# A graph network's first node update: groups of 500 nodes in three overlapped steps

## What was changed

The stage works on groups of four windows (six groups, and a seventh of one window). The three products of a group have 500 columns each. Working tiles and PSUM banks are double, and TensorE's program turns group i, makes the products of group i - 1 and the product back of group i - 2 in each step. The hardware loops are gone; the seven groups are written out. h is transposed straight from `H`, without ScalarE's copy into `st`. The counts of all windows are added and turned once; VectorE spreads them into `spread_counts`, where row k holds window k's counts in that window's columns and zeros elsewhere, and `b2U` has 25 equal rows. The add of c2 to X stands behind the first two groups' sums and the spread.

```diff
...
-        b2U = keep("b2U", [1, D])
+        b2U = keep("b2U", [NW, D])
...
-                    act.copy(b2U[:, :], bank(1, 1, D, 3 * D))
+                    act.copy(b2U[:, :], bank(1, NW, D, 3 * D))
...
-                            nc.tensor.matmul(bank(1, 1, D, 3 * D), b2col[:, :], U1b[:, :], start=True, stop=True).then_inc(turned, 1)
+                            nc.tensor.matmul(bank(1, NW, D, 3 * D), b2col[:, :].broadcast_to([D, NW]), U1b[:, :], start=True, stop=True).then_inc(turned, 1)
...
         edge_pass("mlp", tab_p, None, off_d, "layer0")
         with stage("update0") as (sb, sem):
...
+            FOUR = 4
+            quads = [(w, min(FOUR, NW - w)) for w in range(0, NW, FOUR)]
+            agg = sb("agg", [WN, 2, FOUR, D])
+            aT, hT, uT = (sb(n, [D, 2, FOUR * WN]) for n in ("aT", "hT", "uT"))
+            counts = sb("counts", [WN, NW])
+            spread_counts = sb("spread_counts", [NW, NW, WN])
+            counted, counts_turned, counts_spread = sem("counted"), sem("counts_turned"), sem("counts_spread")
+            agg_ready, turned, a_out, h_out = sem("agg_ready"), sem("turned"), sem("a_out"), sem("h_out")
             mixed1, relu_out, mixed0, added = sem("mixed1"), sem("relu_out"), sem("mixed0"), sem("added")
...
+            biased, keyed, deg_kept = sem("biased"), sem("keyed"), sem("deg_kept")
+            COUNTS = bank(7, NW, WN)
+            def free_after(eng, sem_, i):
+                if i >= 2:
+                    eng.wait_ge(sem_, i - 1)
             with nc.Block() as block:
                 @block.vector
                 def _(dve):
                     v = nc.vector
+                    def add_halves(i):
+                        w, n = quads[i]
+                        free_after(dve, turned, i)
+                        v.tensor_tensor(agg[:, i % 2, 0:n, :], accw[0][:, w:w + n, 0:D], accw[1][:, w:w + n, 0:D],
+                                        ALU.add).then_inc(agg_ready, 1)
+                    v.tensor_tensor(counts[:, :], accw[0][:, :, D + 1], accw[1][:, :, D + 1], ALU.add).then_inc(counted, 1)
+                    add_halves(0)
+                    add_halves(1)
+                    dve.wait_ge(counts_turned, 1)
+                    v.tensor_tensor(spread_counts[:, :, :], COUNTS.unsqueeze(1).broadcast_to([NW, NW, WN]),
+                                    ident[0:NW, 0:NW].unsqueeze(2).broadcast_to([NW, NW, WN]), ALU.mult).then_inc(counts_spread, 1)
+                    v.tensor_tensor(X[:, :, :], X[:, :, :], over_nodes(vecs[:, 7, :]), ALU.add).then_inc(biased, 1)
+                    v.tensor_tensor(deg, accw[0][:, :, D], accw[1][:, :, D], ALU.add).then_inc(deg_kept, 1)
                     v.tensor_scalar(dmeta[:, 0:T, 3], dmeta[:, 0:T, 1], float(P), lane[:, 0:1], ALU.mult, ALU.add).then_inc(keyed, 1)
...
+                    dve.wait_ge(biased, 1)
+                    for i, (w, n) in enumerate(quads):
+                        if i + 2 < len(quads):
+                            add_halves(i + 2)
+                        dve.wait_ge(mixed0, i + 1)
+                        v.tensor_tensor(X[:, w:w + n, :], X[:, w:w + n, :],
+                                        bank(6 + i % 2, WN, n * D).rearrange("p (w d) -> p w d", w=n), ALU.add).then_inc(added, 1)
                 @block.scalar
                 def _(act):
...
+                    def evacuate(i):
+                        n = quads[i][1]
+                        act.wait_ge(turned, i + 1)
+                        free_after(act, mixed1, i)
+                        act.copy(hT[:, i % 2, 0:n * WN], bank(2 + i % 2, D, n * WN)).then_inc(h_out, 1)
+                        act.copy(aT[:, i % 2, 0:n * WN], bank(i % 2, D, n * WN)).then_inc(a_out, 1)
+                    def relu_out_of_psum(i):
+                        n = quads[i][1]
+                        act.wait_ge(mixed1, i + 1)
+                        free_after(act, mixed0, i)
+                        nc.scalar.activation(uT[:, i % 2, 0:n * WN], bank(4 + i % 2, D, n * WN), ACT.Relu,
+                                             bias=c1col[:, 0:1]).then_inc(relu_out, 1)
+                    for i in range(len(quads)):
+                        evacuate(i)
+                        if i >= 1:
+                            relu_out_of_psum(i - 1)
+                    relu_out_of_psum(len(quads) - 1)
                 @block.tensor
                 def _(pe):
...
+                    def turn_rows(i):
+                        w, n = quads[i]
+                        free_after(pe, h_out, i)
+                        for k in range(n):
+                            nc.tensor.transpose(bank(2 + i % 2, D, WN, k * WN), H[:, w + k, :], ident[0:WN, 0:WN])
+                        pe.wait_ge(agg_ready, i + 1)
+                        free_after(pe, a_out, i)
+                        for k in range(n):
+                            last = nc.tensor.transpose(bank(i % 2, D, WN, k * WN), agg[:, i % 2, k, :], ident[0:WN, 0:WN])
                         last.then_inc(turned, 1)
...
+                    def mix_rows(i):
+                        w, n = quads[i]
+                        o = bank(4 + i % 2, D, n * WN)
+                        pe.wait_ge(h_out, i + 1)
+                        free_after(pe, relu_out, i)
+                        nc.tensor.matmul(o, U1a[:, :], hT[:, i % 2, 0:n * WN], start=True, stop=False)
+                        pe.wait_ge(a_out, i + 1)
+                        nc.tensor.matmul(o, W2U[:, :], aT[:, i % 2, 0:n * WN], start=False, stop=False)
+                        if i == 0:
+                            pe.wait_ge(counts_spread, 1)
+                        nc.tensor.matmul(o, b2U[:, :], spread_counts[:, w:w + n, :].rearrange("k w n -> k (w n)"),
+                                         start=False, stop=True).then_inc(mixed1, 1)
+                    def mix_back(i):
+                        n = quads[i][1]
+                        pe.wait_ge(relu_out, i + 1)
+                        free_after(pe, added, i)
+                        for k in range(n):
+                            last = nc.tensor.matmul(bank(6 + i % 2, WN, D, k * D), uT[:, i % 2, k * WN:(k + 1) * WN], U2s[:, :],
+                                                    start=True, stop=True)
                         last.then_inc(mixed0, 1)
+                    pe.wait_ge(counted, 1)
+                    nc.tensor.transpose(COUNTS, counts[:, :], ident[0:WN, 0:WN]).then_inc(counts_turned, 1)
+                    for i in range(len(quads) + 2):
+                        if i < len(quads):
+                            turn_rows(i)
+                        if 1 <= i <= len(quads):
+                            mix_rows(i - 1)
+                        if i >= 2:
+                            mix_back(i - 2)
         def second_norm(dve, link, squared, rooted):
```

More of the change, by code:

```diff
@@ L1264, in program @@
         with stage("update0") as (sb, sem):
[L1267 to L1272, removed]
-            mixed1, relu_out, mixed0, added = sem("mixed1"), sem("relu_out"), sem("mixed0"), sem("added")
-            keyed, deg_kept = sem("keyed"), sem("deg_kept")
+            FOUR = 4
[6 more added lines that the diff above has]
+            agg_ready, turned, a_out, h_out = sem("agg_ready"), sem("turned"), sem("a_out"), sem("h_out")
+            mixed1, relu_out, mixed0, added = sem("mixed1"), sem("relu_out"), sem("mixed0"), sem("added")
+            biased, keyed, deg_kept = sem("biased"), sem("keyed"), sem("deg_kept")
[3 more added lines that the diff above has]
+                    eng.wait_ge(sem_, i - 1)
             with nc.Block() as block:
@@ L1278, in _ @@
                     v = nc.vector
-                    v.tensor_scalar(dmeta[:, 0:T, 3], dmeta[:, 0:T, 1], float(P), lane[:, 0:1], ALU.mult, ALU.add).then_inc(keyed, 1)
[L1281 to L1306, removed]
+                    def add_halves(i):
[3 more added lines that the diff above has]
+                                        ALU.add).then_inc(agg_ready, 1)
@@ L1330, in _ @@
+                    relu_out_of_psum(len(quads) - 1)
                 @block.tensor
                 def _(pe):
[L1332 to L1339, removed]
-                        last.then_inc(turned, 1)
[L1341 to L1351, removed]
-                        last.then_inc(mixed0, 1)
```

## What the kernel has to compute

```python
    x = x + _L0_gnn_ref(h, edge_attr_64, ...)
...
        h = jax.nn.relu(msg_in @ W1 + b1)
        messages = h @ W2 + b2
        aggregated = jax.ops.segment_sum(messages, dst, num_segments=x.shape[0])
        upd_in = jnp.concatenate([x, aggregated], axis=-1)
        u = jax.nn.relu(upd_in @ U1 + c1)
        return u @ U2 + c2
```

## Where the time went without the edit

| | |
|---|---|
| time, median of 3 runs | 4862.52 us (4859.08 to 4873.5) |
| the profiled execution's own time | 4866.92 us |
| its span | 4865.2 us |
| TensorE matmul busy | 3550.7 us (73%) |
| VectorE busy | 3459.2 us (71%) |
| ScalarE busy | 1303.2 us (27%) |
| GpSimd busy | 3161.6 us (65%) |
| mean granted clock of TensorE | 0.723 |

### One profiled run, no edit

How to read it: one execution, slowest core, us unless ns; L and a number is a source line. 1 busy time by engine, 2 the same in 40 slices (tenths; PEclk the granted TensorE clock), 3 DMA queues, 4 the chain that set the end, 5 groups by cost and what they waited for, 6 DMA issues and landing times. The chain is left out here.

```text
span 4865.2 us, 126450 instructions
## 1 busy us (share of the span) xinstructions
PE 3550.7 (73%) x30677; PEld 2914.0 (60%) x30678; DVE 3459.2 (71%) x11649; ACT 1303.2 (27%) x6391; POOL 3161.6 (65%) x3325
## 2 busy tenths in 40 slices
PE   0477104999995787853999699987999478886686
PEld 0111003777764555533999599986999357775675
DVE  9999203555544766667999799989999667676676
ACT  0000002333322433321222222222222122221564
POOL 2877774777631777742777577775777277775564
PEclk9999655555556555556999799998999655555787
DMA  5122222232220111121111211121111255555232
GB/s 165 37 46 44 46 44 54 76 75 74 73 36 24 51 50 51 50 25 47 51 51 51 46 51 51 51 49 48 52 51 51 36 145 152 154 153 112 85 95 71
DMA packets 314993, 325.54 MB, mean 67 GB/s; under 512 B 120186, under 2 KB 262437, under 8 KB 314799
## 3 DMA queue, kind: packets, MB, share of 16 engines
q0 software_dynamic: 105584, 203.98, 18.1%
q1 hardware_dynamic: 209340, 120.76, 8.8%
HBM read 252.62 MB, written 71.43 MB: 67 GB/s over the span
## 5 line engine op out<-in xcount | busy, mean ns | idle before, releaser
L755 POOL DMA_INDIRECT hop_gbuf<-table,hop_slot x1122 | 1098.1, 979 | 506.0 <-issue 303.0
L755 POOL DMA_INDIRECT layer_gbuf<-table,layer_slot x880 | 866.1, 984 | 494.2 <-issue 262.8
L952 PE MATMUL PS<-held,hop_nodes 125*128 125x128 bf16 x14850 | 929.6, 220 | 21.3 <-DVE hop_nodes L1133 21.3
L1195 DVE TENSOR_TENSOR acc<-PS,acc 125x129 f32 (+3 forms) x2640 | 650.1, 285 | 399.5 <-PE PS L1025 218.2
L952 PEld LDWEIGHTS PS<-held,hop_nodes 125*128 125x128 bf16 x14850 | 882.8, 98 | 31.5 <-DVE hop_nodes L1133 22.5
L311 POOL DMA_INDIRECT dst_rows<-places_rowbuf,places_placebuf x425 | 540.4, 1272 | 221.2 <-issue 219.7
L755 POOL DMA_INDIRECT scores_gbuf<-tab_kv,scores_slot x440 | 430.5, 978 | 231.2 <-issue 122.9
L1025 PE MATMUL PS<-layer_hm,layer_S 128*125 128x130 f32 (+1 forms) x1760 | 532.3, 457 | 36.9 <-DVE acc L1195 25.8
L842 ACT COPY hop_lt<-PS 96x256 bf16<-96x256 bf16 x660 | 243.4, 369 | 1063.2 <-PE PS L969 1030.6
L1025 PE MATMUL PS<-hop_hm,hop_S 128*125 128x129 f32 x2640 | 452.6, 295 | 73.6 <-DVE acc L1195 65.3
L1133 DVE TENSOR_SCALAR hop_nodes<-lines,node_id 125x384 bf16 (+1 forms) x1650 | 468.8, 336 | 32.6 <-DMA lines<-ends_line 20.7
(11 more groups left out here) (347 smaller groups left out, 6488.8 us busy)
## 6 DMA issues: line engine op xcount, KB each, us to landing
edge_v<-scores_gbuf SPq DMA_DIRECT2D x220, 128.0 KB, 2.6
attend_gbuf<-edge_v SPq DMA_DIRECT2D x220, 128.0 KB
hop_gbuf<-table,hop_slot POOLq DMA_INDIRECT x1122
dst_rows<-places_zeros SPq DMA_DIRECT2D x1, 14960.0 KB, 52.2
layer_rows<-dst_rows SPq DMA_DIRECT2D x220, 68.0 KB, 1.9
layer_gbuf<-table,layer_slot POOLq DMA_INDIRECT x880
scores_gbuf<-tab_kv,scores_slot POOLq DMA_INDIRECT x440
places_rowbuf<-in_edge_attr_dram SPq DMA_DIRECT2D x25, 281.2 KB
```

Source lines behind the costliest of these rows:

```text
L755: pool.indirect_dma_start(out=gbuf[:, p, k, :], out_offset=None, in_=table, in_offset=bass.IndirectOffsetOnAxis(ap=slot[:, p, k:k + 1], ax ...
L952: last = nc.tensor.matmul(local_at[:, b * P:(b + 1) * P], nodes[:, p, i, b * P:(b + 1) * P], held3[:, w0 + i, c, :], start=False, stop=(w0 ...
L1195: v.tensor_tensor(a, summed_at(p, WIDTH)[:, k, :], a, ALU.add).then_inc(added, 1)
```

## Measured

Change in run time: -1.0%.

The changed kernel takes 4815.74 us (median of 4 runs, 4810.51 to 4818.85) where the kernel before took 4861.1 us (median of 4 runs). That is 45 us less, a ratio of 0.990 with a 95% interval of 0.988 to 0.992. The forecast was 4828 us with a range of 4812 to 4842: the time lies in the range, 12 us under the likeliest case and 4 us above its lower end.

A forecast was written before the change was run, and what follows sets the result against it. The prediction took TensorE, in series with everything else, to bound the stage: 11 + 33 + 12.5 = 56.5 us plus some 4 us, shortened to about 58 from 93 us. Gaining 35 us, it predicted 4828 us, range 4812 to 4842.

The forecast's parts named there:

- TensorE stood in series with the other engines: In the stage before, only one step runs at a time; a group of five windows takes 18.6 us, the stage 93 us.
- products of 500 columns: In the stage's three products, 6.25 x 6 wide passes should take 31 to 34 us where 47 us stood.
- hidden handovers: In each group of the stage, handovers of about 3.3 us should overlap with TensorE's own work.
- a few full-clock stretches shorten that, as they did before, to about 58 us: In the changed stage, some full-clock stretches were to cut the low-clock 60.5 us to about 58 us.
- The sum before it, 60.5 us: Stage at the low clock: 11 transposes, 33 products, 12.5 back, plus some 4 us of start, stall and tail.
- 35 were forecast: Gain of the stage: 93 us before less 58 us after, 35 us.
- A pass of 500 columns: In the stage's products, one wide pass should take 0.83 to 0.9 us, judged from the streaming rate of transposes.
- The stall ahead of the third group: The spread of the counts, ahead of the bias add, may hold the third group's sums for 1 to 2 us.
- a wait of the written-out program for its instructions: The unrolled program may also wait some us for its instructions.
- all on the path: The stage's whole 35 us gain should shorten the kernel, since a barrier closes the stage.
- The way to slower: Denser matmul work costs later slices granted clock: 49 us lost against 35 won, ending at 4877 us; slower 0.02.

## Review

### Why the prediction was right, and where its size was off

**The mechanism was right as far as it went; its largest term was missing.** The prediction said that TensorE stood in series with the other engines: 18.6 us for a group of 625 nodes, of which only some 15 us were TensorE's own work. It said that products of 500 columns and hidden handovers (the waits for another engine's result between two steps) would shorten that. With both undone (products of 125 columns, one group at a time, the rest of the change kept) the kernel took 4865.25 us, a ratio to the kernel before of 1.0008 (0.9998 to 1.0018). So without these two parts nothing of the gain is left. With the wide products undone alone the ratio was 0.993, and with the overlap undone alone 0.9945; with both parts it is 0.990. The main cause of the gain is one that the prediction gave next to nothing: with both parts in place TensorE was granted the full clock for nearly the whole stage, 0.96 where 0.55 was granted before.

**The main cause in numbers.** Take a group of 500 nodes. With neither part it took 14.26 us, all at the low clock of 1.2 GHz. With the overlap it took 11.63 us at the low clock and, in the same execution once the clock had risen, 7.11 us. With the wide products too it took 5.81 us at the full clock of 2.4 GHz. Along this path 2.6 us of the 8.45 us come from hiding the handovers, 4.5 us from the clock and 1.3 us from the width. So the largest share is the doubled clock. In another order the shares shift: at the low clock six passes of 500 columns take 5.0 to 5.5 us (0.83 us each in the changed kernel, 0.91 us with one group at a time) where 24 passes of 125 columns take 7.4 us, so the width is worth 1.9 to 2.4 us there. The clock stays the largest: a low-clock group with both parts would take about 9.2 to 9.7 us, an estimate from these rows (14.26 less 2.6 and less 1.9 to 2.4), and the clock takes it to 5.81 us.

**The step that missed** is "a few full-clock stretches shorten that, as they did before, to about 58 us". The sum before it, 60.5 us with TensorE at the low clock throughout, is borne out: 6.25 groups of 9.2 to 9.7 us and the 4 us of start and tail are 61.5 to 64.6 us, an estimate, as no run held this stage at the low clock. But the granted clock of the stage rose from 0.55 to 0.96, and the stage took 41.4 us instead of 58. The prediction carried the clock of before over to the new code; it followed from how the stage was written. In the profiled executions every kernel with wide and overlapped products (the changed one, the one with its products made twice, the one with two overlapped steps, the one with the third group's sums earlier) had 0.94 to 0.96 here, overlap alone 0.69, width alone 0.63, neither 0.50 and the kernel before 0.55.

**That the time lay in the range was in part luck.** The stage gave 52.2 us where 35 were forecast. Had the whole kernel gained as much, it would have taken 4808.9 us, below the range of 4812 to 4842. The medians differ by only 45.4 us: 3.4 us came back in the next stage, and the rest lies within what the unchanged remainder of the program varies by, 3304 to 3316 us from the next edge pass's first gather to the end in the eight profiles.

**What let the clock rise stays open in part.** It was not the clock at which the stage began. With the products made twice, and with the third group's sums earlier, the stage began at the low clock and the clock rose 4.3 us later, about 0.5 us into the first pass of 500 columns; with overlap and narrow products it began at the low clock too and rose only after 36 us. With one group at a time and wide products the clock swung once a group, 0.50 for some 6 us and 0.93 for some 4 us, in step with the group's waits. The Trainium skill, "TensorE: Matmul & The Clock Gate", section "A second HAM failure mode: psum-queue depth-cycling", tells of a bf16 kernel in which frequent small idles of TensorE between groups of matmuls make the clock swing between its two levels; this trace agrees. Being busy is not enough, though. With overlap and narrow products TensorE was busy 34.1 of 36.3 us and stayed at 0.50 throughout, and in the edge pass ahead of the stage it was busy nearly all of 418 us at 0.50. The Trainium skill, "TensorE: Matmul & The Clock Gate", section "What's actually happening", has the clock set by how busy the engine has lately been; by the profile's busy time alone these traces don't bear it out. The wide products differ in that TensorE streams longer behind each weight load (12 passes of 500 columns and two of 125 for each product, instead of 50 of 125), but no run isolated that from the rest. As the rise in the two stages above came so soon behind the first wide pass, it is not shown either whether the width brings the full clock or only keeps it.

**Smaller points.** A pass of 500 columns was put at 0.83 to 0.9 us at the low clock and took 0.83 us in the changed kernel. The stall ahead of the third group, behind VectorE's spread of the counts and its c2 add, was put at 1 to 2 us and was 2.95 us. Adding the third group's sums ahead of the c2 add removed it; that kernel's ratio of 0.9895 (0.9878 to 0.9911) is not to be told from 0.990. The handovers were not all hidden: 0.95 us a group remain, in which TensorE waits for sums that VectorE adds behind an add into X. The forecast also named a wait of the written-out program for its instructions: in the stage of the changed kernel every wait of a matmul of 0.6 us or more ends on a VectorE instruction, so none shows.

**That the whole gain would reach the kernel's end** ("all on the path") was right for the 52.2 us of the stage, nearly: 3.4 us came back in the next stage. Its first matmuls ran at the low clock in both kernels, but the rise came after 20 of its 75 TensorE passes before, and after 50 of them now. The same next stage took 41.8 to 45.2 us in the eight profiles, without any change in it, and the kernel with its products made twice, at a clock of 0.96 in the stage ahead, had 41.8 us; so the 3.4 us are not shown to be a price of the change. The spans of the two profiled executions differ by 50.0 us and the medians by 45.4 us, since the profiled execution of before took 4866.92 us, 5.8 us above its median.

**The way to slower** was that denser matmul work would cost clock later. Making all three products twice put TensorE at 51 of 56 us busy in this stage, at a clock of 0.96, and the kernel took 4819.52 us beside 4855.79 us of the kernel before on the same chip. The next edge pass of the changed kernel ran at 0.58, where 0.59 was granted before. No such cost shows.

### What to carry to other kernels

When a stage goes through all engines one after the other, price its overlap twice: by the waits it hides, and by what TensorE's work costs at the other clock level, read from the same instructions in rows at either level. Give a forecast of such a change two cases, clock unchanged and clock full, rather than one in between: here they were some 60 us and 41 us for the stage. Stop adding steps to the overlap once TensorE's remaining wait is for an engine's order of work: here two overlapped steps did as well as three (5.57 against 5.81 us a group), and moving one VectorE instruction removed 3 us of waiting in the trace, though the kernel's time does not tell the two apart.

### What the runs showed of the hardware

- The same float32 group of TensorE (four windows of 125 nodes, products of 125 columns) took 11.63 us at the low clock and 7.11 us at the full one, within one execution. The ratio is 1.6 and not 2: a window's six narrow passes went from 1.86 to 1.05 us only, and the wait for VectorE's sums grew from 0.55 to 0.95 us a group.
- Per 125 columns, a pass in a stream of narrow float32 products took 0.31 us at the low clock and 0.175 us at the full one (1.05 us for a window's six passes); in a wide product it took 0.21 to 0.23 us at the low clock, and 0.12 us at the full one (2.81 us for a group's six passes of 500 columns; the first two alone 0.105 us). So width is worth 0.08 to 0.10 us a pass at the low clock and 0.06 us at the full one.
- The clock of a stretch is not given by its place or by its busy share. It was 0.50 over 418 us of nearly unbroken TensorE work in one stage, and 0.96 with TensorE busy 32 of 41 us in the next. The kernel with wide products and one group at a time, whose clock swung in the stage, ran in 4827 to 4847 us unchanged, at a mean clock of 0.727 to 0.723.
